# A fused state-space and FFN layer: diagonal blocks stored by state, read by TensorE with a stride

**Trace summary.** The page is one execution under the profiler, slowest core; times in us unless marked ns, Lnnn a source line. Parts: engine busy times, 40 slices in busy tenths (PEclk is TensorE's granted clock), DMA queues, the critical chain, the costliest instruction groups (busy, mean ns, idle before and its releaser), DMA issues.

```text
span 2855.6 us, 34171 instructions; the slowest of 8 cores (2831.2 to 2855.6 us)
## 1 busy us (share of the span) xinstructions
PE 1968.8 (69%) x8790; PEld 888.7 (31%) x8790; DVE 1968.3 (69%) x2207; ACT 1475.8 (52%) x2413; POOL 1295.5 (45%) x1113
## 2 busy tenths in 40 slices
PE   0364447555545787866497889986976799596987
PEld 0121123222212333332243334432433344242333
DVE  0143548676678886698578888894898889884440
ACT  0144559666544458875454457764443567440440
POOL 0023437444444664433365665664665656582000
PEclk9986779776767998987799999998988899798999
DMA  9768988666565556566946552247455222746576
GB/s 121 169 160 167 211 206 271 187 172 168 149 160 173 174 147 199 164 184 168 223 138 207 166 152 78 74 108 182 151 172 164 76 80 78 167 153 219 178 191 192
DMA packets 417901, 464.05 MB, mean 163 GB/s; under 512 B 283568, under 2 KB 329008, under 8 KB 417072
## 3 DMA queue, kind: packets, MB, share of 16 engines
q1 hardware_dynamic: 416640, 440.76, 54.7%
q0 software_dynamic: 1072, 21.10, 6.2%
HBM read 369.51 MB, written 100.79 MB: 165 GB/s over the span
## 4 chain that ended last, share of the span: by engine, by line
PE 33%; DVE 18%; DMA 15%; ACT 12%; issue 10%; SPq 6%; DVEq 5%; POOL 1%; ACTq 0%; POOLq 0%
PE ps L1321 9%; DVE H_t L1218 9%; PE ps L1342 6%; DMA w_s<-wv 4%; PE ps L1286 4%; DMA xt<-x 4%; ACT a_t L897 4%; PE ps L1331 4%; PE u_ps L1368 3%; SPq L744 3%; PE y_ps L1353 3%; PE ps L1295 2%; ACT pf L973 2%; DVE diag L1176 2%; DVE p16a L1199 1%
## 5 line engine op out<-in xcount | busy, mean ns | idle before, releaser
L864 POOL TENSOR_TENSOR hc<-H_t,Cb 128x512 bf16<-128x512 f32 x1024 | 1211.0, 1187 | 1170.7 <-DVE H_t L1218 1163.0
L1218 DVE TENSOR_TENSOR_SCAN H_t<-a_t,h_state,u_ps 128x512 f32<-128x512 f32 x1024 | 1250.6, 1263 | 199.9 <-PE u_ps L1368 94.1
L897 ACT ACTIVATE a_t<-dtb,A_all 128x512 f32<-128x512 bf16 x1024 | 680.6, 713 | 188.4 <-DVE H_t L1218 187.6
L1368 PE MATMUL u_ps<-diag,wT 128*128 128x256 bf16 x2048 | 349.2, 299 | 407.2 <-DVE H_t L1218 406.5
L1321 PE MATMUL ps<-wF,xqF 128*128 128x512 fp8e4 x2048 | 490.2, 394 | 62.9 <-ACT gu L943 52.5
L1353 PE MATMUL y_ps<-hc,ident 128*128 128x512 bf16 x1024 | 335.0, 412 | 137.3 <-DVE ysum L1209 70.9
L1368 PEld LDWEIGHTS u_ps<-diag,wT 128*128 128x128 bf16 x2048 | 198.5, 104 | 625.1 <-issue 537.7
L891 ACT COPY h_state<-H_t 128x2 f32<-128x2 f32 x384 | 72.7, 189 | 501.4 <-DVE H_t L1218 500.0
L1321 PEld LDWEIGHTS ps<-wF,xqF 128*128 128x128 bf16 x2048 | 205.4, 101 | 305.0 <-issue 106.0
L1295 PE MATMUL ps<-xnF,wI 128*128 128x512 bf16 x768 | 233.7, 461 | 92.0 <-DMA wI<-win_s 62.7
L1286 PE MATMUL ps<-xs,wF 128*128 128x512 bf16 x1024 | 280.0, 430 | 8.0 <-ACT gu L943 3.8
(11 more groups left out here) (81 smaller groups left out, 1344.3 us busy)
## 6 DMA issues: line engine op xcount, KB each, us to landing
wF<-wq_s SPq DMA_DIRECT2D x144, 512.0 KB, 3.9
wI<-win_s SPq DMA_DIRECT2D x128, 256.0 KB, 4.8
wF<-wdt_s SPq DMA_DIRECT2D x64, 512.0 KB, 4.9
pf<-w_g SPq DMA_DIRECT2D x64, 512.0 KB, 5.8
pf<-w_u SPq DMA_DIRECT2D x64, 512.0 KB, 5.5
wF<-wout_s SPq DMA_DIRECT2D x64, 512.0 KB, 4.5
xt<-w_d SPq DMA_DIRECT2D x64, 512.0 KB, 4.6
xt<-x SPq DMA_DIRECT2D x32, 512.0 KB, 6.4
```

Of the source, the lines that this page charges most:

```text
L864: gp.tensor_tensor(blk(hc, t % RC), blk(H_t, t % RH), blk(Cb, t % N), ALU.mult).then_inc(s_hc, 1)
L897: sc.activation(blk(a_t, tau % RA), blk(dtb, k % 3), ACTF.Exp, scale=A_all[:, tau % SL:tau % SL + 1]).then_inc(s_exp, 1)
L1218: ve.tensor_tensor_scan(blk(H_t, tau % RH), blk(a_t, tau % RA), u_tile(tau), h_state[:, at:at + 1], ALU.mult, ALU.add).then_inc(s_scan, 1)
L1368: m = te.matmul(u_ps[:, at:at + 256], blk(wT[k % 3], b, 128), diag[:, dg:dg + 256], start=True, stop=True)
```

**Starting point.**

- time, median of 3 runs: 2857.16 us (2855.17 to 2862.16)
- the profiled execution's own time: 2857.12 us
- its span, slowest core: 2855.6 us (cores 2831.2 to 2855.6)
- PE busy: 1968.8 us, 69%
- DVE busy: 1968.3 us, 69%
- ACT busy, POOL busy: 1475.8 us (52%), 1295.5 us (45%)
- mean granted clock of TensorE: 0.852 to 0.863 by core
- scan's first and last step: 186.7 us, 2582.5 us

**Task.**

```python
# layer norm, then a selective scan with N = 16 states per channel (d = 2048 channels)
xz = einsum('bld,ed->ble', layernorm(x), W_in); x_ssm, z = split(xz, 2)
B_mat = einsum('bld,nd->bln', x_ssm, W_B); C_mat = einsum('bld,nd->bln', x_ssm, W_C)
dt = softplus(einsum('bld,ed->ble', x_ssm, W_dt) + b_dt)
def step(h, inp):                       # over the 2048 tokens
    h = exp(dt_t[..., None] * A) * h + (dt_t * x_t)[..., None] * B_t[:, None, :]
    return h, einsum('bdn,bn->bd', h, C_t)
y = (scan(step) + x_ssm * D) * silu(z)
x = x + einsum('ble,de->bld', y, W_out) * sigmoid(output_gate)
x = x + bitlinear_ffn(layernorm(x))     # gate, up and down with quantised operands
```

**Change tried.**

`BT` (the B values, bf16) becomes `BTf` (f32). A block of `diag` now holds its two states one after the other, 128 columns each, and each state's 128 columns are the identity times one column of `BTf`: 16 instructions of 128 x 128 in a group where 8 instructions of 128 x 256 stood. TensorE's moving operand takes the columns in the old order, first of one state, then of the other, so its reads step by 128 elements between neighbouring columns. What is computed into `u_ps`, and how the scan reads it, stays.

```diff
-    BT = keep("BT", [128, 4 * N], BF16)
+    BTf = keep("BTf", [128, 4 * N], F32)
...
-                ve.tensor_copy(BT[:, :].rearrange("t (b n) -> t b n", b=4),
+                ve.tensor_copy(BTf[:, :].rearrange("t (b n) -> t b n", b=4),
...
-            for i in range(2):
-                dst = diag[:, :].rearrange("t (b q j n) -> t b q j n", b=4, q=8, n=2)[
-                    :, :, 2 * q + i, :, :]
-                col = BT[:, :].rearrange("t (b q n) -> t b q n", b=4, n=2)[
-                    :, :, 2 * q + i, :]
-                for b in range(4):
-                    o = ve.tensor_tensor(
-                        dst[:, b, :, :], ident[:, :].unsqueeze(2).to_broadcast([128, 128, 2]),
-                        col[:, b, :].unsqueeze(1).to_broadcast([128, 128, 2]), ALU.mult)
+            for b in range(4):
+                for n in range(4 * q, 4 * q + 4):
+                    at = (b * N + n) * 128
+                    ve.tensor_scalar_mul(diag[:, at:at + 128], ident[:, :],
+                                         BTf[:, b * N + n:b * N + n + 1])
...
                 m = te.matmul(u_ps[:, at:at + 256], blk(wT[k % 3], b, 128),
-                              diag[:, dg:dg + 256], start=True, stop=True)
+                              diag[:, dg:dg + 256].rearrange("t (n j) -> t j n", n=2),
+                              start=True, stop=True)
```

**Outcome.** Slower: a run takes 2.6% more time than it did.

The changed kernel is slower: 2930.99 and 2936.0 us, against a median of 2859.66 us before; the ratio is 1.0258, with a 95% interval of 1.0224 to 1.0293.

What follows compares the result with a forecast made beforehand. The prediction took TensorE and VectorE to limit the kernel in turn where the change acts. TensorE's 60 us loss minus VectorE's 18 us gain made it about 42 us slower: 2898 us, range 2825 to 2935.

Steps and rivals of the forecast that it cites:

- The step that TensorE works through these matmuls without a gap: Long stretches of later chunks: waits run on TensorE without a gap; u matmuls about 3% of the chain, some 85 us.
- The first term: TensorE's u matmuls: the strided read at half rate, 0.88 us a group instead of 0.44, adds 60 of 85 us.
- The bound: TensorE's strided read of the moving operand: from no loss to half the rate, 0.88 us a group at half.
- The allowance for stretches of lower clock: U matmuls on the chain: they lose less where the clock is already low, so 60 of the 85 us.
- The second term: VectorE's diagonal blocks: 0.6 to 2.1 us saved in each of 12 groups amid the scan, 18 us taken.
- The price itself: VectorE's new 128 x 128 products: 100 to 195 ns each, 1.6 to 3.1 us a group of sixteen.
- this subtraction: VectorE's groups amid the scan: new price of 1.6 to 3.1 us taken off 3.72 us, saving 0.6 to 2.1.
- The strongest way to the other side: TensorE reads the stride at full rate, only VectorE's 18 to 25 us gain stays: near 2836 us; faster had chance 0.32.

**Why the prediction was right on the side and short on the size.**

The forecast was 2898 us, slower, from two terms: TensorE 60 us slower by the strided read, VectorE 18 us faster by the new blocks. Measured were about 2933 us, just inside the end of the range at 2935: the two terms missed the same way, one too small as a loss and the other too large as a gain.

The main cause is the order in which TensorE reads its moving operand. With that order alone put back, and all else of the change kept, the kernel took 2855.4 and 2855.8 us, the time before. The loss of about 75 us (78 against that run, 74 against the kernel before) is the stride's, and it comes from u matmuls, the matmuls that read `diag`, which take 0.97 us for a group of four instead of 0.44.

The step that TensorE works through these matmuls without a gap, so that their time falls on the path, held: their part of the chain of waits went from 3.3% of 2855.6 us, 94 us, to 6.9% of 2934.5 us, 202 us. That is more than the kernel lost, as the rest of the chain grew shorter by some 29 us. The three chunks in which TensorE had been busy 75 to 83% grew by 21 to 28 us each. The first chunk, where TensorE was busy 53%, did not grow.

The first term was too small. It took half the rate, 0.88 us a group, as the worst case, and 60 of 85 us on the path. The group took 0.97 us, 2.2 times as long, and the kernel lost about 75 us by it. The bound was not one: read with a step of eight columns, a group took 1.80 us, four times as long as when read in the stored order. The allowance for stretches of lower clock was right: there an unstrided group already took 1.01 us in the timeline before, and a strided one 1.13; at the higher clock they took 0.60 and 1.13. What added TensorE time costs may also depend on the clock that comes with it: with each u matmul issued twice and no stride, a group of 0.87 us, the kernel lost about 47 us, and its other matmuls recorded 1557 us, against 1597 with the stride and 1620 before. That the clock makes the whole of this difference was not tested.

The second term was too large. The new products were put at 100 to 195 ns each, a group at 1.6 to 3.1 us, and this was taken off the whole 3.72 us of an old group. The price itself was right: the new products follow one another by 163 ns, and a group ahead of the scan, beside which GpSimd is idle, took 2.69 us. But an old group there took 2.76 us. In the 3.72 us, about 1 us was a single product that lasted 1.38 us beside a GpSimd instruction, and the new groups have one that lasts 1.15 us. So a group amid the scan fell from 3.72 us only to 3.52. Twelve groups times 0.2 us is 2.4 us, the recorded busy time of all blocks fell from 60.0 to 57.6 us, and with the stride taken out no gain could be seen. The step that failed is this subtraction: it counted the pause as work of the old products, to be saved with them.

The strongest way to the other side, a strided read at full rate with a gain of 18 to 25 us, did not come about on either count: the read was 2.2 times slower, and the gain about 2 us.

**What to carry to other kernels.**

When a layout is changed to please the engine that writes, price the engine that reads first: `diag` is written in 16 groups a run and read by 2048 matmuls, so 2.4 us of VectorE time were bought with 231 us of recorded TensorE time. A stride on the moving operand can cost on every column; if an interleave is wanted, runs of two neighbouring columns kept most of the rate here (0.54 us a group, against 0.97 for single ones and 0.44 as stored). Before a new price is subtracted from an old time, look whether the old time holds a wait that will stay: here about 1 of 3.72 us. And look at busy share by stage to see how much of an engine's added time will show: in this kernel nothing at 53% busy, 38 to 52% of it at 75 to 83%.

**What the runs showed of the hardware.**

- The strided read runs at a rate that does not follow TensorE's clock. The trace's list of the u matmuls (duration min/median/max in ns) reads, before and after:

```profile
L1368 PE MATMUL u_ps<-diag,wT x2048: 269/273/421, 178.7 to 2580.9; 128*128 128x256 bf16 x187
```

```profile
L1364 PE MATMUL u_ps<-diag,wT x2048: 402/404/447, 185.0 to 2660.3; 128*128 128x256 bf16 x187
```

  Unit reads spread from 269 to 421 ns between the granted 2.4 and 1.2 GHz; strided ones stay at 402 to 447 in stages whose mean granted clock runs from 0.72 to 0.94. A group in a stretch granted 1.2 GHz (0.50), before and then after:

```profile
271.23 1.01 PE L1368 MATMUL u_ps<-diag,wT 128*128 128x256 bf16 x4 [0.18 <-DVE H_t L1218]
```

```profile
276.46 1.13 PE L1364 MATMUL u_ps<-diag,wT 128*128 128x256 bf16 x4 [0.60 <-DVE H_t L1214]
```

  At 2.4 GHz the same view, which counts to the end of the last matmul and not to the next start, gives 0.60 and 1.13 us. So the stride costs 0.12 us a group at the lower level and 0.53 at the higher.

- Steps of 2, 4 and 8 bf16 columns took 0.46, 0.91 and 1.80 us for four matmuls of 256 columns, against 0.44 as stored. The Trainium skill's page "SBUF — State Buffer", section "Door 1: The DMA port swizzle", says that consecutive accesses to one 16-byte line run at full bandwidth, with at least two hits in a line. The runs agree that leaving a line can cost: in the change's order each column lies 256 bytes from the last, and a group took 0.97 us. They do not agree that two hits are enough: a step of 4 columns, 8 bytes, makes two and took double. Nor does the count of changes of line alone give the time: a step of 8 columns changes line at each column as the change's order does, and took 1.80 us.

- VectorE's writes have such a price too: the same eight products took 3.72 us a group where neighbouring results lay side by side and 9.71 us where they lay 128 columns apart.

- In each group amid the scan (the 12 of the later chunks and the last of the first chunk's), before and after, the product of blocks that began just after a GpSimd instruction lasted 1.14 to 1.38 us, until that had ended, where the others lasted about 0.24 us (128 columns) or 0.41 us (256). In the three groups ahead of the scan none did; no run tested the cause.
